# A decoder layer on eight cores: early packs from two DMA queues, eight padding steps, one transfer for the small constants, and a new order table

## The chip, the cores and the metric

The kernel runs on 8 cores of one Trainium2 chip. Each core has TensorE (PE), VectorE (DVE), ScalarE (ACT), GpSimd (POOL) and SyncE (SP), which run their own instruction lists and meet at semaphores. The metric is the device time in microseconds of the slowest core. All cores do the same work on 16 of the 128 sequences each, without exchange.

## The reference

One pre-norm decoder layer on x of 128 x 128 x 256 in float32: self-attention with a 64-wide latent for keys and values and rotary embedding, cross-attention to a context, and a feed-forward layer with one shared expert and 8 routed experts, of which the two likeliest count.

```python
def reference(x, ctx, ...):
    x = x + self_attention(layernorm(x))        # q = x Wq; lat = norm(x Wdkv) * gamma + beta
                                                # k = lat Wuk; v = lat Wuv; rotary(q, k); causal softmax
    x = x + cross_attention(layernorm(x), ctx)  # q = x w1' + b1; k = ctx w2' + b2; v = ctx w3' + b3; out w4' + b4
    h = layernorm(x)
    shared = (silu(h Sg) * (h Su)) Sd
    p = softmax(h router); coef = p where among the two largest of 8, else 0
    routed = sum over e of coef[e] * (silu(h Gate[e]) * (h Up[e])) Down[e]
    return x + shared + routed
```

## The kernel before

A core works in 8 blocks of two sequences (256 tokens). Each block goes through these chains of steps, which the order tables name by letters: I (self-attention input: norm, query projection, rotary, latent, keys, values), S and T (self-attention of the first and the second sequence), K (context: keys and values of the cross-attention), X (norm and query projection of the cross-attention), C and D (cross-attention of the two sequences), F (feed-forward; G in the last block). W is the loading and splitting of the weights, Z the constants and the padding, M a group of 4 warm-up transposes of TensorE. All matrices are split in a high and a low float16 half: ScalarE casts the high half, VectorE or GpSimd subtracts it and writes the low one, TensorE multiplies three products of them.

The weights come in 15 chunks (0 and 1: queries and latent, 2: latent weights, 3 and 4: cross keys and values, 5 and 6: output weights and cross queries, 7 and 8: shared expert, 9 to 14: the experts). Four staging buffers hold them; from chunk 4 on SP waits until VectorE has written the low half of the chunk that held the buffer (L594), and ScalarE casts the high half (L743).

Before a score matmul, queries and keys are packed: per head 96 rows hold the high and low halves in the places that the three products need. This packing is done by DMA from SBUF to SBUF (`pack`, L582 for the self-attention, 12 transfers for queries and 12 for keys of a block: 8 with the high halves, 4 with the low; L586 for the cross-attention, 6 and 6: 4 high, 2 low). Its target tiles `q_packed` and `k_packed` exist twice, for even and odd blocks. Unused rows of `q_packed` must be zero and a column of `values` must be one, which GpSimd's memsets do once (`pad`, L673 and L674).

Each engine executes its steps in the order that its string in the table `ORDER` gives, written out for all blocks. The order is fixed; an instruction that waits holds everything behind it on its engine. SP issues all DMAs: loads, packs, the spreading of the experts' coefficients, and stores.

Names used below: `self_qk_hi` is the cast of the rotated queries or keys (L763), `cross_qk_hi` that of the cross-attention's (L810), `outT` a copy of the attention's output (L840), `probs` the exponentials (L834), `top_score` the row maxima on VectorE (L1060), L1303, L1316, L1318 and L1327 the score matmuls, L1149 all projections, L1191 the warm-up.

Of the kernel before, what the change touches and what calls it, by code (L numbers as in the profile page):

```python
# [7 lines left out]
F32 = mybir.dt.float32  # L8
# [10 lines left out]
P = 128  # L19
BATCH, SEQ, D = 128, 128, 256  # L20
# [10 lines left out]
KT = D // P  # L31
# [33 lines left out]
WIDE_COLS = _at  # L65
LAT = {"k": 0, "v": D}
# [80 lines left out]

def padding_chain():

    return [(PADDING, "constants", 0)] + [(PADDING, "pad", n) for n in range(4)]  # L150

def weight_chain():

    steps = []
    for n in range(len(CHUNKS)):
# [8 lines left out]
          "M": [(WARM, "warm", 0)]}  # L165

def blocks_of(letter):

    if letter in "WZM":  # L170
        return range(1)
    return {"F": range(NBLOCKS - 1), "G": range(NBLOCKS - 1, NBLOCKS)}.get(letter, range(NBLOCKS))
# [9 lines left out]
             "exp", "out_copy", "feature_hi", "router_exp", "tanh", "coef_copy", "split_hi"),  # L182
# [1294 lines left out]
```

## Time and profile before

| | |
|---|---|
| median of 3 runs | 503.28 us (503.04 to 503.72) |
| profiled execution | 501.51 us |
| its span on the slowest core (core 2) | 499.8 us (cores: 492.7 to 499.8) |
| PE busy | 446.6 us (89%), 5532 matmuls |
| DVE busy | 351.9 us (70%) |
| ACT busy | 226.5 us (45%) |
| POOL busy | 233.7 us (47%) |
| DMA packets | 43311, mean 74 GB/s |
| chain by engine | PE 44%, SPq 18%, DVE 14%, POOL 7%, DMA 7% |

The span runs from the first to the last instruction of a core. "SPq" is the queue of SyncE, that is the time in which it issues DMAs; "ACTq" is the same for ScalarE. A busy PE is not a PE at its peak: matmuls overlap, and at the lower of the two clocks the same work counts for more busy time.

### The profile page before, as it was taken

The page shows a single profiled execution, that of the slowest core. Times are in us where ns is not written, and L with a number is a line of the kernel's source. Part 1 is how long each engine was busy: PE and PEld are TensorE (multiplying, and loading weights), DVE is VectorE, ACT ScalarE, POOL GpSimd, SP SyncE. Part 2 cuts the span into 40 slices and gives each one's busy share as a digit, 9 for nine tenths or more (in the row PEclk, how much of TensorE's full clock was granted, in tenths as well). Part 3 has the DMA queues.
Part 4 walks back from the last instruction along what each step waited for, and adds up shares of the span by engine and source line. Part 5 has one row for each costly group of instructions (what it writes and reads, how often), then busy time and mean ns, then how long its engine had stood idle before and what let it go on. Part 6 is the DMA issues. An engine that isn't in the chain of part 4 may idle for free.

```text
span 499.8 us, 13841 instructions; the slowest of 8 cores (492.7 to 499.8 us)
## 1 busy us (share of the span) xinstructions
PE 446.6 (89%) x5532; PEld 390.9 (78%) x5532; DVE 351.9 (70%) x927; ACT 226.5 (45%) x494; POOL 233.7 (47%) x305
## 2 busy tenths in 40 slices
PE   7676767799799989998999999999999998977996
PEld 6565656688688978897888888997888887856884
DVE  5755669898687769686887698657855884578443
ACT  2431636556354535453544554454444543442432
POOL 9432716455146732674266625663246223512664
PEclk9897979899899989999999999999999999999999
DMA  7534554312231122303230223122210121002201
GB/s 190 148 87 116 124 182 119 96 42 58 74 115 48 39 80 74 108 17 75 70 123 22 72 66 112 30 51 68 95 47 0 55 86 34 2 24 85 86 1 42
DMA packets 43311, 37.01 MB, mean 74 GB/s; under 512 B 4848, under 2 KB 40432, under 8 KB 42224
## 3 DMA queue, kind: packets, MB, share of 16 engines
q1 hardware_dynamic: 43248, 36.14, 24.9%
q8 instruction: 43, 0.70, 0.6%
q14 instruction: 20, 0.16, 0.1%
HBM read 21.38 MB, written 2.16 MB: 47 GB/s over the span
## 4 chain that ended last, share of the span: by engine, by line
PE 44%; SPq 18%; DVE 14%; POOL 7%; DMA 7%; issue 6%; ACT 3%; POOLq 0%; DVEq 0%; ACTq 0%
SPq L582 12%; PE gate_up_bank L1149 10%; PE down_bank L1149 5%; SPq L586 5%; PE setup_bank L1149 5%; PE out_bank L1344 4%; PE score_bank L1318 3%; PE score_bank L1316 3%; PE score_bank L1327 3%; DMA q_packed_crosso<-cross_qk_lo 2%; DVE top_score L1060 2%; PE out_bank L1352 2%; PE out_bank L1149 2%; DMA coef_rows<-in_wide 2%; POOL hidden_c L729 1%
## 5 line engine op out<-in xcount | busy, mean ns | idle before, releaser
L1060 DVE TENSOR_REDUCE top_score<-score_bank 128x4 bf16<-128x512 f32 x128 | 86.0, 684 | 33.1 <-PE score_bank L1316 32.7
L734 POOL TENSOR_TENSOR hidden_lo<-hidden_c,hidden_hi 128x256 f16<-128x256 f32 x70 | 47.0, 671 | 88.6 <-ACT hidden_hi L869 87.6
L834 ACT ACTIVATE probs<-score_bank 128x512 f32<-128x512 f32 x100 | 57.5, 596 | 48.2 <-PE score_bank L1327 42.7
L1149 PE MATMUL gate_up_bank<-xT_hi_ffn,wide_hi 128*128 128x256 f16 x280 | 76.5, 273 | 0.3 <-ACT coefT_ffn L862 0.3
L1149 PE MATMUL gate_up_bank<-xT_lo_ffn,wide_hi 128*128 128x256 f16 x280 | 76.3, 273 | 0.0
L1149 PE MATMUL gate_up_bank<-xT_hi_ffn,wide_lo 128*128 128x256 f16 x280 | 76.3, 272 | 0.0
L701 POOL TENSOR_SCALAR_AFFINE_SELECT probs<-probs 128x512 f32<-128x512 f32 x64 | 42.8, 675 | 40.2 <-ACT probs L834 40.0
L729 POOL TENSOR_TENSOR hidden_c<-hidden,coef_rows 128x256 f32<-128x256 f32 x56 | 40.8, 729 | 43.8 <-DVE hidden L1125 41.7
L1115 DVE SCALAR_TENSOR_TENSOR gated<-tanh_sb,gate_up_bank 128x256 f32<-128x256 f32 x70 | 29.2, 417 | 35.3 <-ACT tanh_sb L855 34.7
L869 ACT CAST hidden_hi<-hidden_c 128x256 f16<-128x256 f32 x70 | 28.3, 404 | 45.3 <-POOL hidden_c L729 43.3
L855 ACT ACTIVATE tanh_sb<-gate_up_bank 128x256 f32<-128x256 f32 x70 | 26.8, 383 | 45.6 <-PE gate_up_bank L1149 45.5
L1327 PE MATMUL score_bank<-minus_ident,top_score 128*128 128x128 bf16 x400 | 39.8, 222 | 0.0
L712 POOL TENSOR_TENSOR rotary_parts<-rotary_parts 128x512 f32<-128x512 f32 x16 | 20.7, 1293 | 31.2 <-DVE rotary_parts L984 31.1
L1149 PE MATMUL down_bank<-down_hi,hidden_hi 128*128 128x256 f16 x112 | 30.7, 274 | 1.2 <-POOL hidden_lo L734 1.0
L1316 PE MATMUL score_bank<-k_packed_crosso,q_packed_crosso 96*128 96x128 f16 x256 | 23.9, 222 | 8.7 <-DMA q_packed_crosso<-cross_qk_lo 8.7
L1149 PE MATMUL down_bank<-down_hi,hidden_lo 128*128 128x256 f16 x112 | 30.6, 273 | 0.0
L1149 PE MATMUL down_bank<-down_lo,hidden_hi 128*128 128x256 f16 x112 | 30.5, 272 | 0.0
L1149 PEld LDWEIGHTS gate_up_bank<-xT_hi_ffn,wide_hi 128*128 128x128 f16 x280 | 27.4, 98 | 3.3 <-ACT coefT_ffn L862 0.5
L1149 PEld LDWEIGHTS gate_up_bank<-xT_hi_ffn,wide_lo 128*128 128x128 f16 x280 | 27.4, 98 | 3.3
L1149 PEld LDWEIGHTS gate_up_bank<-xT_lo_ffn,wide_hi 128*128 128x128 f16 x280 | 27.5, 98 | 2.9
L1303 PE MATMUL score_bank<-causal_bf,ident_bf 128*128 128x128 bf16 x256 | 25.7, 225 | 3.3 <-issue 3.3
L1327 PEld LDWEIGHTS score_bank<-minus_ident,top_score 128*128 128x128 bf16 x400 | 27.5, 99 | 0.0
(276 smaller groups left out, 1262.3 us busy)
## 6 DMA issues: line engine op xcount, KB each, us to landing
coef_rows<-coef_scratch_ffn SPq DMA_DIRECT2D x7, 1024.0 KB, 4.9
x_in<-in_x SPq DMA_DIRECT2D x8, 256.0 KB, 2.9
ctxT_in<-in_ctxT SPq DMA_DIRECT2D x16, 128.0 KB, 3.0
x_again<-in_x SPq DMA_DIRECT2D x8, 256.0 KB, 3.1
q_packed_selfo<-self_qk_hi SPq DMA_DIRECT2D x64, 32.0 KB
k_packed_crosso<-cross_qk_hi SPq DMA_DIRECT2D x32, 64.0 KB, 2.5
k_packed_selfo<-self_qk_hi SPq DMA_DIRECT2D x64, 32.0 KB
q_packed_crosso<-cross_qk_hi SPq DMA_DIRECT2D x32, 64.0 KB, 2.6
```

Source lines behind the costliest of these rows:

```text
L582: sp.dma_start(to[r + a * n:r + (a + 1) * n, :, :], src[half * (P // 2):(half + 1) * (P // 2), 2 * what + a, :]).then_inc(packed_sem, 16)
L701: nc.gpsimd.affine_select(out=weights, in_=weights, compare_op=ALU.is_ge, fill=0.0, base=0, pattern=[[0, HG], [1, SEQ]], channel_multiplie ...
L729: nc.gpsimd.tensor_tensor(f.hidden_c[:, n % 2, :], f.hidden[:, n % 2, :], f.coef_rows[:, e, :], ALU.mult).then_inc(f.hidden_scaled.sem, 1)
L734: nc.gpsimd.tensor_tensor(f.hidden_lo[:, n % 2, :], f.hidden_c[:, n % 2, :], f.hidden_hi[:, n % 2, :], ALU.subtract).then_inc(f.hidden_lo_ ...
L834: nc.scalar.activation(probs[s][:, g * HG:(g + 1) * HG, :], bank[:, :].rearrange("p (h q) -> p h q", h=HG), ACT.Exp, scale=SCORE_SCALE).th ...
L855: nc.scalar.activation(f.tanh_sb[:, :], f.gate_up_bank[n % 2][:, 0:T], ACT.Tanh, scale=0.5 / WS).then_inc(f.tanh_done.sem, 1)
L869: nc.scalar.copy(f.hidden_hi[:, n % 2, :], f.hidden_c[:, n % 2, :]).then_inc(f.hidden_hi_done.sem, 1)
L1060: nc.vector.reduce_max(top_score[s][:, heads:heads + HG], banks[0][:, :].rearrange("p (h k) -> p h k", h=HG), AX_X).then_inc(maxed[z][s].s ...
L1115: nc.vector.scalar_tensor_tensor(out=f.gated[:, :], in0=f.tanh_sb[:, :], scalar=1.0, in1=f.gate_up_bank[n % 2][:, 0:T], op0=ALU.add, op1=A ...
L1149: last = mm(dst, a, b, start=(n == 1 and not opened), stop=(closes and n == 3 * len(pairs)), skip_group_check=True)
L1316: last = mm(dst, q, keys, start=(k == 0 and not masks), stop=True, skip_group_check=True)
L1327: last = mm(bank[:, k * SEQ:(k + 1) * SEQ], top_score[s][:, head:head + 1].to_broadcast([P, P]), minus_ident[:, :], start=False, stop=True ...
```

## The change

The diff has five parts. The first two blocks' packs are issued from two queues: of the high halves' transfers (8 in the self-attention, 4 in the cross-attention) ScalarE now issues three quarters (6 and 3) in new steps `pack_hi`, letter P, and SP the rest and the low halves; from block 2 on SP issues all, as before. The four padding steps of two memsets each become eight steps of one, and each reader waits only for its own. Gamma, beta, the four biases and the causal mask lie in one array and one tile and come in one transfer; the rotary table has a semaphore of its own. The order strings of all five engines are new. M occurs 40 times instead of 33.

```diff
+EARLY_PACKS = 2
+EARLY_PACK_ORDER = ((SELF_OUT, QUERIES), (SELF_OUT, KEYS), (CROSS_OUT, KEYS), (CROSS_OUT, QUERIES))
...
+CONSTANT_WIDTHS = (("gamma", 1), ("beta", 1), ("b1", KT), ("b2", KT), ("b3", D), ("b4", D), ("causal", SEQ))
...
+PADS = [(z, half, what) for half in range(2) for z in (SELF_OUT, CROSS_OUT) for what in ("queries", "values")]
...
-    return [(PADDING, "constants", 0)] + [(PADDING, "pad", n) for n in range(4)]
+    return [(PADDING, "constants", 0)] + [(PADDING, "pad", n) for n in range(len(PADS))]
...
     SYNC: (
-        "SWIWWKWIKIIWWKKIWWIIWWKSIWXIIISIXKKFIISIXKFKIFISIXKFKIFISIXKFKFISIXKFFSXKFFXFFGFG"),
+        "WWWIKWWIWIWKWKWKISWIWIKIXISIIIIXFSIKKSIIXIFFKIXKSFIKIFKXIKSIFFKSXIIKFFXFSKFXFFGFG"),
...
+        def by_scalar(b, transfers):
+
+            return 3 * len(transfers) // 4 if b < EARLY_PACKS else 0
...
-                if b < 2:
-
-                    sp.wait_ge(padding_ready, 1 + 2 * ATT.index(z) + b)
+            def pack(b, z, what):
+
+                if b < 2 and what == QUERIES:
+
+                    sp.wait_ge(padding_ready, pads_until(z, b, "queries"))
...
+                    for to, src in transfers[by_scalar(b, transfers) if part == 0 else 0:]:
+                        sp.dma_start(to, src).then_inc(packs_done[what][z].sem, 16)
...
-            for dst, src in ((rotary_sb[:, :, :].rearrange("p a t -> p (a t)"), rotary_table),
-                             (gamma_sb[:, :], gamma), (beta_sb[:, :], beta), (b1_sb[:, :], b1),
-                             (b2_sb[:, :], b2), (b3_sb[:, :], b3), (b4_sb[:, :], b4), (causal_sb[:, :], causal)):
-                sp.dma_start(dst, src).then_inc(constants_loaded, 16)
+            sp.dma_start(constants_sb[:, :], constants).then_inc(constants_loaded, 16)
+            sp.dma_start(rotary_sb[:, :, :].rearrange("p a t -> p (a t)"), rotary_table).then_inc(rotary_loaded, 16)
...
-            def pad(z, half):
-                nc.gpsimd.memset(q_packed[z][half][0:K_ROWS, :, :, :].bitcast(F32), 0.0)
-                nc.gpsimd.memset(values[z][half][:, :, :, :], 1.0).then_inc(padding_ready, 1)
+            def pad(z, half, what):
+                if what == "queries":
+                    nc.gpsimd.memset(q_packed[z][half][0:K_ROWS, :, :, :].bitcast(F32), 0.0).then_inc(padding_ready, 1)
+                else:
+                    nc.gpsimd.memset(values[z][half][:, :, :, :], 1.0).then_inc(padding_ready, 1)
...
+                if kind == "pack_hi":
+                    attention, what = EARLY_PACK_ORDER[n]
+                    if what == QUERIES:
+                        act.wait_ge(padding_ready, pads_until(attention, b, "queries"))
+                    done, k = split_done(attention, what, 0)
+                    act.wait_ge(done.sem, done.at(b, k))
+                    transfers = packed_rows(b, attention, what, 0)
+                    for to, src in transfers[:by_scalar(b, transfers)]:
+                        nc.scalar.dma_start(to, src).then_inc(packs_done[what][attention].sem, 16)
```

How the new order moves instructions is shown at three places. The first is SP's list from the load of chunk 7 on, before (`coef_rows` and `x2_halves` are staging buffers of the chunks, a 0 or 1 behind a packed tile is the even or odd block):

```order
L594 DMA coef_rows<-in_wide 128x776
L582 DMA q_packed_selfo0<-self_qk_hi 8x8x256 x8
L582 DMA q_packed_selfo0<-self_qk_lo 8x8x256 x4
L586 DMA k_packed_crosso0<-cross_qk_hi 16x8x256 x4
L586 DMA k_packed_crosso0<-cross_qk_lo 16x8x256 x2
L582 DMA k_packed_selfo0<-self_qk_hi 8x8x256 x8
L582 DMA k_packed_selfo0<-self_qk_lo 8x8x256 x4
L553 DMA x_in<-in_x 128x2x256
L594 DMA x2_halves<-in_wide 128x776
L594 DMA coef_rows<-in_wide 128x1024
```

and the same stretch of SP now, where six high-half transfers of each self-attention pack are gone to ScalarE:

```order
L629 DMA coef_rows<-in_wide 128x776
L629 DMA x2_halves<-in_wide 128x776
L621 DMA q_packed_selfo0<-self_qk_hi 8x8x256 x2
L621 DMA q_packed_selfo0<-self_qk_lo 8x8x256 x4
L629 DMA coef_rows<-in_wide 128x1024
L621 DMA k_packed_selfo0<-self_qk_hi 8x8x256 x2
L621 DMA k_packed_selfo0<-self_qk_lo 8x8x256 x4
L629 DMA x2_halves<-in_wide 128x1024
L621 DMA k_packed_crosso0<-cross_qk_hi 16x8x256
L621 DMA k_packed_crosso0<-cross_qk_lo 16x8x256 x2
L629 DMA coef_rows<-in_wide 128x1024
```

Chunks 8 to 11 now stand between the packs, and the cross keys behind the self keys.

The second place is ScalarE behind block 0's self-attention, before (`probs` are exponentials):

```order
L840 COPY outT1<-out_bank1 128x512
L840 COPY outT0<-out_bank0 128x512
L754 CAST xT_hi_self<-setup_bank 128x512
L844 CAST headsT_hi<-out_bank1 128x2x128
L844 CAST headsT_hi<-out_bank0 128x2x128
L743 ACTIVATE wide_hi<-x2_halves 128x1024
L763 CAST self_qk_hi<-rotary_parts 128x512
L743 ACTIVATE down_hi<-coef_rows 128x1024
L834 ACTIVATE probs1<-gate_up_bank1 128x512
```

and now:

```order
L778 CAST xT_hi_cross<-down_bank 128x512
L767 ACTIVATE down_hi<-x2_halves 128x1024
L778 CAST xT_hi_self<-setup_bank 128x512
L834 ACTIVATE cross_qk_hi<-down_bank,b1_scaled 128x256 x2
L846 DMA q_packed_crosso0<-cross_qk_hi 16x8x256 x3
L846 DMA q_packed_selfo1<-self_qk_hi 8x8x256 x6
L846 DMA k_packed_selfo1<-self_qk_hi 8x8x256 x6
L867 ACTIVATE probs0<-gate_up_bank0 128x512
```

The next exponentials behind the first self-attention were those of block 1's self-attention; now they are those of block 0's cross-attention, and 15 DMA issues stand ahead of them. TensorE's list is turned in the same way: block 0's cross scores come ahead of block 1's self scores.

The third place is SP in block 4, before, where the cross queries' pack stands behind both self packs of block 6:

```order
L648 DMA coef_rows<-coef_scratch_ffn 128x2048
L582 DMA q_packed_selfo0<-self_qk_hi 8x8x256 x8
L582 DMA q_packed_selfo0<-self_qk_lo 8x8x256 x4
L620 DMA x_again<-in_x 128x2x256
L582 DMA k_packed_selfo0<-self_qk_hi 8x8x256 x8
L582 DMA k_packed_selfo0<-self_qk_lo 8x8x256 x4
L586 DMA q_packed_crosso0<-cross_qk_hi 16x8x256 x4
L586 DMA q_packed_crosso0<-cross_qk_lo 16x8x256 x2
```

and now, ahead of them:

```order
L605 DMA ctxT_in<-in_ctxT 128x2x128 x2
L621 DMA q_packed_crosso0<-cross_qk_hi 16x8x256 x4
L621 DMA q_packed_crosso0<-cross_qk_lo 16x8x256 x2
L621 DMA q_packed_selfo0<-self_qk_hi 8x8x256 x8
L621 DMA q_packed_selfo0<-self_qk_lo 8x8x256 x4
```

## Rows read from the trace of the kernel before

**Rows 1.** Stretches: bounds, length, busy us (instructions) of each engine, PEclk, DMA share, GB/s

```profile
20.00:45.00 25.00, 15.44 (x138) 12.96 (x138) 13.94 (x39) 8.54 (x15) 10.54 (x10) 0.98 0.37 96
...
62.40:73.70 11.30, 6.71 (x41) 5.63 (x42) 6.83 (x12) 4.41 (x7) 0.35 (x1) 0.70 0.55 158
73.70:95.00 21.30, 15.00 (x237) 12.83 (x235) 18.25 (x45) 12.22 (x21) 15.02 (x16) 0.93 0.45 129
95.00:151.20 56.20, 51.83 (x762) 45.87 (x759) 48.07 (x134) 28.42 (x59) 21.09 (x25) 0.97 0.26 73
151.20:205.90 54.70, 52.60 (x662) 46.62 (x663) 41.68 (x114) 25.90 (x59) 27.08 (x36) 0.97 0.25 71
```

**Rows 2.** The page, part 4: the chain that ended last, share by line

```profile
SPq L582 12%; PE gate_up_bank L1149 10%; PE down_bank L1149 5%; SPq L586 5%; PE setup_bank L1149 5%; PE out_bank L1344 4%; PE score_bank L1318 3%; PE score_bank L1316 3%; PE score_bank L1327 3%; DMA q_packed_crosso<-cross_qk_lo 2%; DVE top_score L1060 2%; PE out_bank L1352 2%; PE out_bank L1149 2%; DMA coef_rows<-in_wide 2%; POOL hidden_c L729 1%
```

**Rows 3.** Timeline of SP's queue: start us, length us, engine, line, transfer

```profile
23.53 5.37 SPq L582 DMA_DIRECT2D q_packed_selfo<-self_qk_hi  x8
28.94 2.56 SPq L582 DMA_DIRECT2D q_packed_selfo<-self_qk_lo  x4
...
40.79 2.58 SPq L582 DMA_DIRECT2D k_packed_selfo<-self_qk_lo  x4
...
59.91 0.44 SPq L594 DMA_DIRECT2D x_halves<-in_wide  x1
```

**Rows 4.** Line L582 from 20 to 125 us: ns min/median/max, first and last start

```profile
L582 SPq DMA_DIRECT2D q_packed_selfo<-self_qk_lo x16: 602/614/1506, 28.9 to 109.9; - x16
```

**Rows 5.** Timeline of PE: start us, length us, line, tiles, shape, count [idle before]

```profile
45.15 0.59 PE L1303 MATMUL score_bank<-causal_bf,ident_bf 128*128 128x128 bf16 x4 [3.32 <-issue]
...
73.69 0.39 PE L1303 MATMUL score_bank<-causal_bf,ident_bf 128*128 128x128 bf16 x4
```

**Rows 6.** Timeline of ACT, columns as before

```profile
21.95 0.60 ACT L763 CAST self_qk_hi<-rotary_parts 128x512 f16<-128x512 f32 x1
...
63.66 1.06 ACT L743 ACTIVATE wide_hi<-x_halves 128x1024 f16<-128x1024 f32 x1 [4.40 <-DMA x_halves<-in_wide]
65.03 1.06 ACT L743 ACTIVATE wide_hi<-coef_rows 128x1024 f16<-128x1024 f32 x1 [0.30 <-DMA coef_rows<-in_wide]
65.99 1.06 ACT L840 COPY outT<-out_bank 128x512 f32<-128x512 f32 x2
...
77.40 1.32 ACT L834 ACTIVATE probs<-gate_up_bank 128x512 f32<-128x512 f32 x2
...
83.68 0.84 ACT L810 ACTIVATE cross_qk_hi<-down_bank,b_scaled 128x256 f16<-128x256 f32 x2 [1.16 <-PE down_bank L1149]
```

**Rows 7.** Waits of PE in stretches from 60 to 362 us: total, times, longest

```profile
PE out_bank L1352 <- ACT outT L840: 4.2, 1, 4.2
...
PE score_bank L1316 <- DMA q_packed_crosso<-cross_qk_lo: 3.2, 1, 3.2
...
PE score_bank L1316 <- DMA q_packed_crosso<-cross_qk_lo: 1.8, 1, 1.8
...
PE score_bank L1316 <- DMA q_packed_crosso<-cross_qk_lo: 0.5, 1, 0.5
...
PE score_bank L1316 <- DMA q_packed_crosso<-cross_qk_lo: 1.1, 1, 1.1
```

**Rows 8.** Timeline of DVE, columns as before

```profile
4.77 2.44 DVE L906 TENSOR_SCALAR variance_self<-moments_self 128x2 f32<-128x2 f32 x1
...
10.41 3.34 DVE L914 TENSOR_SCALAR x_in<-x_in,moments_self,rstd_self 128x256 f32<-128x256 f32 x2
...
32.26 0.74 DVE L914 TENSOR_SCALAR x_in<-x_in,moments_self,rstd_self 128x256 f32<-128x256 f32 x2 [1.72 <-POOL rstd_self L682]
...
86.18 0.87 DVE L1028 SCALAR_TENSOR_TENSOR cross_qk_lo<-down_bank,b_scaled,cross_qk_hi 128x256 f16<-128x256 f32 x2
```

**Rows 9.** Timeline of POOL, columns as before

```profile
4.49 1.80 POOL L673 MEMSET q_packed_selfo<- 96x2048 f32 x1
...
10.59 1.81 POOL L673 MEMSET q_packed_crosso<- 96x2048 f32 x1
```

**Rows 10.** The chain in order of time: start us, length us, what

```profile
125.58 2.51 DMA q_packed_crosso<-cross_qk_lo
```

More of the change, by code:

```diff
@@ L65 @@
 WIDE_COLS = _at
+CONSTANT_WIDTHS = (("gamma", 1), ("beta", 1), ("b1", KT), ("b2", KT), ("b3", D), ("b4", D), ("causal", SEQ))
+CONSTANTS = {}
+CONSTANT_COLS = 0
+for _name, _n in CONSTANT_WIDTHS:
+    CONSTANTS[_name] = CONSTANT_COLS
+    CONSTANT_COLS += _n
 LAT = {"k": 0, "v": D}
@@ L164 @@
           "C": attention_chain(CROSS_OUT, 0), "D": attention_chain(CROSS_OUT, 1), "F": ffn_chain(FFN), "G": ffn_chain(LAST_FFN),
-          "M": [(WARM, "warm", 0)]}
+          "P": [(PACK, "pack_hi", n) for n in range(len(EARLY_PACK_ORDER))], "M": [(WARM, "warm", 0)]}
 def blocks_of(letter):
@@ L171, in blocks_of @@
         return range(1)
+    if letter == "P":
+        return range(EARLY_PACKS)
     return {"F": range(NBLOCKS - 1), "G": range(NBLOCKS - 1, NBLOCKS)}.get(letter, range(NBLOCKS))
@@ L540, in setup_of, with split_done, packed_rows @@
             return down_bank if (z, b) in EARLY_SETUP else setup_bank
+        packs_done = {QUERIES: queries_packed, KEYS: keys_packed}
+        def split_done(z, what, part):
+            if z == SELF_OUT:
+                return (rotary_hi_done, rotary_lo_done)[part], 1 + what
+            return ((queries_hi_done, queries_lo_done), (keys_hi_done, keys_lo_done))[what][part], 1
+        def by_scalar(b, transfers):
+            return 3 * len(transfers) // 4 if b < EARLY_PACKS else 0
+        def packed_rows(b, z, what, part):
+            src = ((self_qk_hi, self_qk_lo), (cross_qk_hi, cross_qk_lo))[ATT.index(z)][part]
+            dst = (q_packed, k_packed)[what][z][b % 2]
+            moved = []
+            for place in PLACES[what][part]:
+                for half in range(2):
+                    r = half * ROWS + place * HD
+                    to = dst[:, half, :, :] if what == QUERIES else dst
+                    if z == SELF_OUT:
+                        n = HD // 2
+                        moved += [(to[r + a * n:r + (a + 1) * n, :, :],
+                                   src[half * (P // 2):(half + 1) * (P // 2), 2 * what + a, :]) for a in range(2)]
+                    else:
+                        moved.append((to[r:r + HD, :, :], src[:, 2 * what + half, :]))
+            return moved
         block = ctx_stack.enter_context(nc.Block())
@@ L678, in _ @@
                 if kind == "pad":
-                    pad(ATT[n // 2], n % 2)
+                    pad(*PADS[n])
                 if kind == "rstd":
```

115 lines of the change are left out of this document (46 added, 69 removed).

## The prediction

> **What bounds the kernel now.** I read the stretches first [rows 1], then the chain of waits [rows 2], then the queues of the first 100 us. From 151 us on TensorE is busy nearly without a break; in the first 151 us it is not. In 20 to 45 us it works 15.4 of 25.0 us, part of that warm-up transposes; in 62.4 to 73.7 us 6.7 of 11.3, at a granted clock of 0.70. From 73.7 to 95 VectorE is the fuller one (18.3 of 21.3), and from 95 to 151 TensorE (51.8 of 56.2). So there is much to win ahead of 74 us, and little between 74 and 151, where two engines are nearly full.
>
> The chain says what the early idle time waits for: L582 and L586, the pack transfers issued by SyncE, hold 12% and 5% of the span [rows 2]. This is issue time, not transfer: block 0's query pack, 8 + 4 transfers, holds SP from 23.53 to 31.50, one every 0.66 us (614 ns and a gap, [rows 3, 4]), while the DMA engines are 0.37 busy [rows 1]. SP is in its queue without a break from 23.5 to 45; the key pack's last issue ends at 43.4 and the first scores start at 45.15 [rows 3, 5]. Behind the packs stand the weight chunks: chunk 10 is issued only at 59.91 [rows 3], so ScalarE sits 4.4 us before its cast at 63.66, the next chunk's follows at 65.03, and the outT copies, in order behind them, start at 65.99 [rows 6]; TensorE stands idle 4.2 us for that [rows 7]. The first projection ends and block 1's scores start at 73.69 [rows 5].
>
> **The change, part by part.**
>
> *Memsets.* The variance step takes 2.44 us and the two normalise instructions 3.34 us, where block 1's take 0.74 [rows 8]; both stand beside a memset of 1.8 us on GpSimd [rows 9]. After, seven of the eight memsets come behind rotary_lo of block 0. The normalise then ends at 10.41 + 0.74 = 11.15 instead of 13.75: -2.6 on the way to the first query cast. In a sentence of its own: the Trainium skill (SBUF — State Buffer, "SBUF: two separate sides") says that a two-port VectorE operation and a GpSimd operation lock each other out for a whole instruction; the rows agree, and by the same rule the moved memsets can hold VectorE where they now stand.
>
> *Constants.* Seven small loads become one; some six issues of 0.46 us less, 2.8 us of SP, ahead of the context load and chunk 3. The context cast is not late in the rows I follow, so I count nothing. Its cover is ScalarE's order: chunk 3's cast waits for the turned x anyway.
>
> *First scores.* ScalarE's rotary cast at 21.95 [rows 6] stands behind a chunk cast; after, it is ahead of it: 21.95 - 2.6 - 0.9 = 18.4. ScalarE then has in order: chunk 5, chunk 6 (loaded when chunk 4's low half is done, near 15.9, and here near 20.0, by my estimate), two key casts, the latent pair: 22.7. Six DMA issues. The trace shows none on ScalarE; SP's is 0.61 + 0.05 [rows 4]. Below it, a plain load's 0.44 + 0.05 [rows 3] would give 2.9 us; above it the longest of the row, 1.51, 9 us; I take 0.66, the same kind of transfer, thus 4.0, to 26.7. Then a cast of 512 columns takes 0.60 and a chunk's of 1024 1.06 [rows 6], so one of 776 about 0.85 by proportion: chunk 7 (0.85), rotary, context and values casts (1.8), chunk 8 (0.85) end at 30.2. Six issues: 34.1. The cast of block 1's x (0.6), its low half (0.7) and its query projection (1.3, both estimates from the same timelines) now stand ahead of the first scores: 36.7. SP meanwhile issues its 6 of each pack by 32.7. So the first scores start at 36.7 instead of 45.15: **-8.4**.
>
> *First attention.* From scores to the end of the projection it took 73.7 - 45.15 = 28.5. Gone is the 4.2 us stop for outT: chunks 10 to 12 are now issued between the packs, and land before the exponentials end. Block 2's turn and query projection move behind the projection; of the 6.7 us busy in that stretch at the clock of 0.70 [rows 1] I put 2.5 down to them. ScalarE's early wait for a chunk stays in part; I take 1.0 us less of it. 28.5 - 7.7 = 20.8, so the projection ends at 57.5: **-7.8** more, -16.2 together. If the chunks are late all the same, 4.2 comes back.
>
> *The turned order.* Now comes what is paid. Before, block 1's self-attention scores follow at once at 73.69, its first exponential at 77.40 [rows 5, 6]. After, block 0's cross attention comes first, and its queries need the whole way: residual, norm, turn, projection, casts, pack, landing. Before, 73.69 to the query casts at 83.68 is 10.0; with no score tiles of block 1 between, I take 7.0: 64.5. Casts 0.84 and low half 0.87, two SP issues 1.3, landing 2.5 [rows 10]: scores at 70.0. But ScalarE has 3 + 6 + 6 DMA issues in a row ahead of its next exponential: 65.4 + 15 x 0.66 = 75.3. So the first exponential of the second attention comes at 75.2 instead of 77.40: only **-2.2** is left of 16.2.
>
> What was done by then is more, though: the cross norm with its statistics, two low halves of it (0.87 for one, [rows 8]), the latent statistics and chunk 12's low half. On VectorE's timeline between 75 and 87 us these are 5.5 us, seven groups of 0.35 to 1.2, and VectorE is the full engine there [rows 1]. TensorE has 2.2 us more behind it. I take 4.5 of the 5.5: **-4.5**.
>
> *Later blocks.* Blocks 1 to 5 each have a stop of TensorE for q_packed_crosso, 3.2 us the longest, 1.8, 0.5 and 1.1 in blocks 3 to 5 [rows 7], behind 12 self-attention issues. After, blocks 4 to 6 have the cross pack ahead of the self packs, block 3 has the key pack behind it, blocks 1 and 2 are about as before. Of 1.8 + 0.5 + 1.1 = 3.4 I take **-2.5**. Warm-up grows from 33 to 40 steps, all in gaps.
>
> Sum: -2.2 - 4.5 - 2.5 = -9.2. The profiled execution has 499.8 us of span in 501.5; after it has 490.6 in 492.3. The median of the runs shown, 503.28, is 1.8 above its profiled execution; I predict 494.1. The range of the terms: 4.2 back, 3 either way on the 4.5 (DMA issues on ScalarE at 0.49: 15 x 0.17 = -2.6; at 0.86: +3), 2.5 not coming.
>
> **The rivals.**
>
> *The gain is mostly used up (15%).* The second queue brings little, since the transfers of both share the DMA engines, and the moved memsets hold VectorE once more by 2.6 us as in [rows 8], in 20 to 24 us. The early lead then shrinks from 16.2 to about 9, and the cross chain takes it whole. Left is part of the later blocks' 2.5: about -2, 501.3. Against it stand the 0.37 of DMA share and issue after issue without a gap. For it: the row has issues of 1.51 us where SP met a chunk load [rows 4]. In a sentence of its own: the Trainium skill (DMA: Bandwidth & Descriptors, "Issuing engines are not separate DMA queues") says that more issuing engines save only sequencer time, which is "usually small relative to the DMA itself"; here 7.9 us of issue stand against 2.5 of landing, so I weigh the row more.
>
> *Slower, by ScalarE's queue (12%).* A DMA issue blocks ScalarE as a 0.6 us cast does, 36 of them, and 15 in one row ahead of the exponentials. On the way to the second attention's first exponential stand 12 + 15 = 27 of them. At 1.5 us each, the longest of SP's row [rows 4], instead of 0.66 they cost 22.7 more; the chunk waits that stand there anyway hide some 10 of it by my estimate. -9.2 + 12.7 = +3.5, 506.8. The point from which it decides is 0.66 + (9.2 + 10) / 27 = 1.37 us an issue. VectorE and TensorE then wait for exponentials (chain: ACTq at the pack line). The lower clock after the wait, as the 0.70 of [rows 1], adds to it.
>
> *More (18%).* The middle gets the full 5.5, block 2's stop goes too, and the cross chain's idle time is filled by block 2's work: another 6 to 7, near 487.5.
>
> **How the numbers follow.** Forecast 55%, 494.1, own range 490 to 499. A 0.2% step, about 1 us, is what a measurement of this kernel can tell from none. The used-up case lies at -2 with a spread, so 9 of its 15 points are faster and 6 within 0.2%. Faster 55 + 18 + 9 = 82%, same 6%, slower 12%. Range 487 to 502: it leaves out most of the slower case and some of the "more" case.
>
> **What would show it.** First self-attention scores at 36 to 38 us; ACTq issues at the pack line of 0.6 us each; outT copies without a chunk wait near 53; cross scores of block 0 near 70, first exponential behind them near 75, held by ACTq; the stop for q_packed_crosso gone in blocks 3 to 5 and still there in 1 and 2. The forecast fails if ScalarE's issues are over 1 us, if the first scores start after 40, or if VectorE and TensorE between 75 and 147 us are emptier than between 77 and 151 before.

## The result, and the profile after

The changed kernel takes 506.17 us (median of 20 runs, 503.82 to 519.99), the kernel before beside it 503.97. The ratio is 1.0049, with a 95% interval of 1.0028 to 1.0069: slower by some 2.5 us, where I had forecast 9.2 us faster. It lies outside the range of 487 to 502.
The stretches of [rows 1], now of the changed kernel, with the same columns:

```profile
20.00:45.00 25.00, 16.72 (x136) 14.88 (x135) 16.06 (x22) 8.15 (x13) 11.66 (x10) 0.86 0.58 142
...
73.70:95.00 21.30, 14.90 (x189) 12.79 (x191) 15.00 (x32) 7.59 (x15) 6.89 (x7) 0.76 0.26 59
95.00:151.20 56.20, 51.66 (x752) 44.89 (x745) 45.77 (x125) 27.67 (x58) 23.32 (x31) 1.00 0.34 82
```

From 73.7 to 95 us VectorE now works 15.0 us where it worked 18.2, GpSimd 6.9 for 15.0, and TensorE's granted clock is 0.76 for 0.93. The work that I had counted as "done by then" did leave this stretch, but the stretch did not get shorter: it got emptier. The prediction had named this as a sign against it: from 75 to 147 us TensorE is now busy 85% and VectorE 79% of the time, where from 77 to 151 us they were 87% and 85%.

The starts of two early steps and of blocks' results, each the mean over the eight cores of the profiled execution, read from the timelines of TensorE and VectorE. The last column is the last block's result. A single profile moves by some us from run to run, so the steps between columns say more than one column alone. The profiled execution of the kernel before (501.5 us) lies 2.5 us under its median, that of the changed kernel (506.6) near its own:

| kernel | first scores | first values | result 0 | result 3 | result 4 | last |
|---|---|---|---|---|---|---|
| before | 44.1 | 58.9 | 179.3 | 337.4 | 387.3 | 493.0 |
| after | 42.0 | 57.9 | 181.2 | 340.5 | 395.2 | 498.6 |

The kernel starts its attention 2.1 us earlier, has lost that and 1.9 more by block 0's result, and loses another 4.8 between the results of blocks 3 and 4 (54.7 us there, 49.9 before). Behind result 4 it is 2.3 us quicker than before (103.4 for 105.7). Three places had to be explained.

**First place: the way to the first scores.** VectorE's timeline, block 1's normalise, and GpSimd's, beside it:

```profile
31.46 5.92 DVE L947 TENSOR_SCALAR x_in<-x_in,moments_self,rstd_self 128x256 f32<-128x256 f32 x2
```

```profile
31.39 1.15 POOL L718 TENSOR_TENSOR ctxT_lo<-ctxT_in,ctxT_hi 128x512 f16<-128x512 f32 x1
32.48 1.80 POOL L696 MEMSET q_packed_selfo<- 96x2048 f32 x1
34.22 0.95 POOL L698 MEMSET values_selfo<- 128x1024 f32 x1
35.12 1.80 POOL L696 MEMSET q_packed_crosso<- 96x2048 f32 x1
```

The same instruction took 0.74 us in [rows 8]. It now ends at 37.38, 0.46 us behind the last of four GpSimd instructions that ran back to back. TensorE stands for it (start, length, and in brackets the idle time with what ended it), and its first scores come at 43.25:

```profile
37.43 1.12 PE L1191 MATMUL setup_bank<-ident,x_in 128*128 128x128 f32 x4 [5.79 <-DVE x_in L947]
...
43.25 0.39 PE L1336 MATMUL score_bank<-causal_bf,ident_bf 128*128 128x128 bf16 x4
```

**Second place: the turned order.** TensorE's last matmul of the first attention's projection and its first cross scores of block 0, then ScalarE's queue and the exponential behind it:

```profile
64.97 0.27 PE L1182 MATMUL out_bank<-wide_hi,headsT_lo 128*128 128x256 f16 x1
...
79.76 0.40 PE L1349 MATMUL score_bank<-k_packed_crosso,q_packed_crosso 96*128 96x128 f16 x4 [2.68 <-DMA q_packed_crosso<-cross_qk_hi]
```

```profile
74.54 2.35 ACTq L846 DMA_DIRECT2D q_packed_crosso<-cross_qk_hi  x3
76.98 3.93 ACTq L846 DMA_DIRECT2D q_packed_selfo<-self_qk_hi  x6
80.95 3.89 ACTq L846 DMA_DIRECT2D k_packed_selfo<-self_qk_hi  x6
84.95 0.60 ACT L867 ACTIVATE probs<-gate_up_bank 128x512 f32<-128x512 f32 x1 [10.49 <-issue]
```

These are the 15 issues, 0.65 us each in the rows of six and 0.78 in the row of three. The projection ends at 65.24 (forecast 57.5), the cross scores start at 79.76 (70.0), and the exponential at 84.95 (75.2). In the mean over the cores the projection ends 8.2 us earlier than in the kernel before (64.5 for 72.7), but the first exponential behind it, then of block 1's self-attention, now of block 0's cross-attention, comes 8.4 us later (84.3 for 75.9).

**Third place: between blocks 3 and 4.** TensorE's waits from 325 to 380 us, and then SyncE's queue, ScalarE and GpSimd around them:

```profile
PE down_bank L1182 <- POOL hidden_lo L758: 4.4, 1, 4.4
```

```profile
309.55 0.57 SPq L653 DMA_DIRECT2D x_again<-in_x  x1
333.15 2.50 SPq L621 DMA_DIRECT2D q_packed_crosso<-cross_qk_hi  x4
335.69 1.83 SPq L621 DMA_DIRECT2D q_packed_crosso<-cross_qk_lo  x2
337.63 5.24 SPq L621 DMA_DIRECT2D q_packed_selfo<-self_qk_hi  x8
342.92 3.33 SPq L621 DMA_DIRECT2D q_packed_selfo<-self_qk_lo  x4
346.36 5.21 SPq L621 DMA_DIRECT2D k_packed_selfo<-self_qk_hi  x8
351.61 3.40 SPq L621 DMA_DIRECT2D k_packed_selfo<-self_qk_lo  x4
355.12 2.49 SPq L621 DMA_DIRECT2D k_packed_crosso<-cross_qk_hi  x4
357.66 1.24 SPq L621 DMA_DIRECT2D k_packed_crosso<-cross_qk_lo  x2
358.94 0.59 SPq L674 DMA_DIRECT2D out_x<-result  x1
359.57 0.47 SPq L665 DMA_DIRECT2D coef_scratch_ffn<-coefT_ffn  x1
361.70 0.33 SPq L670 DMA_DIRECT2D coef_rows<-coef_scratch_ffn  x1
```

```profile
310.35 0.61 ACT L787 CAST self_qk_hi<-rotary_parts 128x512 f16<-128x512 f32 x1
...
354.74 0.26 ACT L895 COPY coefT_ffn<-gate_up_bank 16x128 f32<-16x128 f32 x1
```

```profile
367.83 0.72 POOL L753 TENSOR_TENSOR hidden_c<-hidden,coef_rows 128x256 f32<-128x256 f32 x1 [8.03 <-issue]
```

SyncE stands for 23 us, from 310.1 to 333.15, at the wait of a cross query pack, while the self query pack behind it in its order has the source of its high half since 310.96. Then it issues 26 us of transfers without a break. The feed-forward's coefficients are ready at 355.0 and go out at 359.57, behind all of that. GpSimd multiplies by them at 367.83, and the chain ends in TensorE's 4.4 us. The stop is there on all eight cores (2.3 to 4.9 us). The stops for q_packed_crosso of [rows 7] in these blocks are indeed gone; this one came for them.

### The profile page after: what moved, and what is told of

Its sections match the earlier page's. It is cut to its first block, busy times and chain, and to the rows that moved or that the text cites. A ratio compares the mean times of both kernels' runs of the same rounds, so it can differ in the third digit from the quotient of the medians.

```text
span 504.8 us, 13891 instructions; the slowest of 8 cores (498.1 to 504.8 us)
## 1 busy us (share of the span) xinstructions
PE 452.2 (90%) x5560; PEld 391.9 (78%) x5560; DVE 354.3 (70%) x927; ACT 223.4 (44%) x494; POOL 230.7 (46%) x305
## 3 DMA queue, kind: packets, MB, share of 16 engines
q10 hardware_dynamic: 3456, 1.57, 1.4%
## 4 chain that ended last, share of the span: by engine, by line
PE 40%; DVE 21%; POOL 12%; issue 9%; SPq 7%; ACT 5%; DMA 5%; ACTq 1%; POOLq 0%; DVEq 0%
PE gate_up_bank L1182 10%; SPq L621 6%; PE down_bank L1182 5%; PE setup_bank L1182 5%; PE score_bank L1349 3%; POOL hidden_c L753 3%; DVE top_score L1093 3%; PE score_bank L1351 3%; PE out_bank L1377 2%; POOL hidden_lo L758 2%; PE score_bank L1360 2%; PE out_bank L1182 2%; PE score_bank L1336 2%; DVE gated L1148 2%; DVE x_in L947 2%
## 5 line engine op out<-in xcount | busy, mean ns | idle before, releaser
L758 POOL TENSOR_TENSOR hidden_lo<-hidden_c,hidden_hi 128x256 f16<-128x256 f32 x70 | 46.9, 670 | 91.9 <-ACT hidden_hi L902 90.8
L867 ACT ACTIVATE probs<-score_bank 128x512 f32<-128x512 f32 x100 | 58.7, 596 | 47.3 <-PE score_bank L1360 37.6
L1182 PE MATMUL gate_up_bank<-xT_hi_ffn,wide_lo 128*128 128x256 f16 x280 | 77.5, 277 | 0.0
L1182 PE MATMUL gate_up_bank<-xT_lo_ffn,wide_hi 128*128 128x256 f16 x280 | 77.4, 277 | 0.0
L725 POOL TENSOR_SCALAR_AFFINE_SELECT probs<-probs 128x512 f32<-128x512 f32 x64 | 41.5, 662 | 40.1 <-ACT probs L867 40.0
L1148 DVE SCALAR_TENSOR_TENSOR gated<-tanh_sb,gate_up_bank 128x256 f32<-128x256 f32 x70 | 29.2, 417 | 43.3 <-ACT tanh_sb L888 43.2
L1349 PE MATMUL score_bank<-k_packed_crosso,q_packed_crosso 96*128 96x128 f16 x256 | 25.5, 229 | 4.3 <-DMA q_packed_crosso<-cross_qk_hi 2.7
L873 ACT COPY outT<-out_bank 128x512 f32<-128x512 f32 x32 | 18.6, 585 | 17.8 <-PE out_bank L1377 17.8
```

The costliest lines, as they stand in the source:

```text
L725: nc.gpsimd.affine_select(out=weights, in_=weights, compare_op=ALU.is_ge, fill=0.0, base=0, pattern=[[0, HG], [1, SEQ]], channel_multiplie ...
L758: nc.gpsimd.tensor_tensor(f.hidden_lo[:, n % 2, :], f.hidden_c[:, n % 2, :], f.hidden_hi[:, n % 2, :], ALU.subtract).then_inc(f.hidden_lo_ ...
L867: nc.scalar.activation(probs[s][:, g * HG:(g + 1) * HG, :], bank[:, :].rearrange("p (h q) -> p h q", h=HG), ACT.Exp, scale=SCORE_SCALE).th ...
L1148: nc.vector.scalar_tensor_tensor(out=f.gated[:, :], in0=f.tanh_sb[:, :], scalar=1.0, in1=f.gate_up_bank[n % 2][:, 0:T], op0=ALU.add, op1=A ...
L1182: last = mm(dst, a, b, start=(n == 1 and not opened), stop=(closes and n == 3 * len(pairs)), skip_group_check=True)
L1349: last = mm(dst, q, keys, start=(k == 0 and not masks), stop=True, skip_group_check=True)
```

## The experiments

Ratios are to the kernel before, timed on the same chip; 0.01 is 5.0 us. Kernels named e stand on the changed kernel, kernels named c take parts of the change apart.

### e1: the memsets in GpSimd's idle stretches

```diff
 POOL (Z is a memset, I a step of the self input, K of the context)
-"ZIKIIIZZZIIIKZZZTIIISZKS..."
+"ZIZZKIIIZZZZIIIKTIIISZKS..."
```

> Five of the memsets stand in GpSimd's idle stretches (two behind block 0's rstd, four behind its first rotary split), none beside block 1's normalise; the rest is the changed kernel. Theory A (back-to-back GpSimd work holds VectorE's one instruction): block 1's normalise takes 0.7 to 1.9 us, not 5.9, and the first scores of the slowest core start 4 to 5 us earlier, near 38.5 to 39.5 us in place of 43.3; the whole kernel gains 1 to 4 us of 506.2 if the later stages pass it on. Rival (the normalise is long for another reason, the load of block 1's rows or the matmuls' clock): it stays at 5 to 6 us and the time within 0.5 us. Second rival (a gain, but used up by the ScalarE queue's transfers behind 74 us): first scores earlier by 4 us, the time the same within 1 us.

Measured: 502.83 us, ratio 0.9984 (0.9956 to 1.0012). Block 1's normalise and GpSimd beside it:

```profile
31.66 1.57 DVE L947 TENSOR_SCALAR x_in<-x_in,moments_self,rstd_self 128x256 f32<-128x256 f32 x2
```

```profile
31.59 1.16 POOL L718 TENSOR_TENSOR ctxT_lo<-ctxT_in,ctxT_hi 128x512 f16<-128x512 f32 x1
```

With one GpSimd instruction beside it the same normalise takes 1.57 us, and again ends 0.5 us behind it. First scores come at 37.6 in the mean (42.0 in the changed kernel), on core 6 at 37.21. So it is GpSimd's work that holds it, and the place is worth 3.3 us of the kernel's time (0.0065 of the ratio; the two intervals, 0.9956 to 1.0012 and 1.0028 to 1.0069, are apart).

The kernel before showed the same at block 0: its normalise, 10.41 to 13.75 us in [rows 8], ends 0.47 us behind the last of two memsets, the one of [rows 9] and this one right behind it:

```profile
12.33 0.95 POOL L674 MEMSET values_crosso<- 128x1024 f32 x1
```

The normalise is two instructions. Their shortest, median and longest time in ns in the changed kernel, on core 6 and then on core 7, are:

```profile
L947 DVE TENSOR_SCALAR x_in<-x_in,moments_self,rstd_self x2: 395/2999/5603, 31.5 to 37.0; 128x256 f32<-128x256 f32 x2
L947 DVE TENSOR_SCALAR x_in<-x_in,moments_self,rstd_self x2: 1967/2914/3860, 31.4 to 35.2; 128x256 f32<-128x256 f32 x2
```

On seven of the eight cores the first one waits through all four GpSimd instructions (5.60 to 5.62 us) and the second takes 0.40. On core 7 the first gets in ahead of the last memset and the second waits for that one. The sum is about the same (5.75 us). In the kernel before, at block 0, it got in between two memsets on six of the eight cores, so a gap can let VectorE in, but need not.

### e2: block 1's packs by SyncE alone

```diff
-EARLY_PACKS = 2
+EARLY_PACKS = 1
```

and the four P steps of block 1 leave ScalarE's row.

> Block 1's packs are issued by SyncE alone, as in the kernel before; ScalarE keeps its share for block 0. Theory A (the twelve issues of block 1's self attention stand on ScalarE ahead of the exponentials): the first exponential of the second attention starts 4 us or more earlier than 84.95 us, the idle time of 10.5 us ahead of it falls under 6, and block 0's result comes 2 to 4 us earlier; the whole kernel 1 to 4 us below 506.2. Rival (TensorE's order and clock set that stage, not the issues): the exponential moves, but block 0's result stays within 1 us. Second rival (SyncE then is late with block 2's loads): block 0's result later by 1 us or more.

Measured: 508.55 us, ratio 1.0089 (1.0056 to 1.0122). My theory fell: it is not faster, if anything 2 us slower (the two intervals overlap). ScalarE's timeline on core 4:

```profile
74.62 1.90 ACTq L846 DMA_DIRECT2D q_packed_crosso<-cross_qk_hi  x3
81.54 0.60 ACT L867 ACTIVATE probs<-gate_up_bank 128x512 f32<-128x512 f32 x1 [7.01 <-PE gate_up_bank L1360]
...
85.09 0.60 ACT L867 ACTIVATE probs<-gate_up_bank 128x512 f32<-128x512 f32 x1 [2.45 <-PE gate_up_bank L1360]
```

With the twelve issues gone, ScalarE waits for TensorE instead, 7.0 and then 2.4 us. In the mean over the cores the first exponential comes 2.1 us behind the cross scores in place of 5.1, but block 1's self scores start 13.1 us behind them in both kernels. That is the rival's reading: the exponential moves and the stage does not. TensorE has the lower clock there, in this kernel (core 4, two stretches of 7 us):

```profile
77.00:84.00 7.00, 3.09 (x32) 2.47 (x28) 4.66 (x14) 1.10 (x2) 3.95 (x4) 0.75 0.22 37
84.00:91.00 7.00, 6.61 (x60) 6.15 (x61) 6.14 (x8) 3.15 (x6) 1.43 (x2) 0.52 0.21 54
```

A granted clock of 0.52 is the level of 1.2 GHz for nearly the whole stretch; it came after TensorE's wait for the cross queries' pack (3.09 of 7.0 us busy). How much of the 13.1 us is due to that clock no run shows. The issues on ScalarE did not set the pace of this stage. What the issues on SyncE cost instead I can bound only: block 0's result stands at 182.1 in the mean, 104.3 us behind the cross scores, where it was 102.0.

### e3: two pairs of steps of SyncE turned back

```diff
 SYNC (X the cross query pack, I the self query pack, K key packs or loads)
-"...FKXIKSIFFKSXIIKFF..."
+"...FKIXKSIFFKSIXIKFF..."
```

> In two later blocks SyncE's self query pack stands ahead of the cross query pack again, nothing else is changed. Theory A (SyncE waits 23.6 us for the cross queries with a ready pack behind them, then issues 22 us of packs in a row, and the coefficients of the feed-forward stand behind those): the coefficient transfer of block 3 starts within 1 us of its copy on ScalarE, not 4.8 us behind, the 4.4 us stop of TensorE for hidden_lo goes under 1 us, and the kernel gains 2 to 5 us. Rival (the stop is hidden work, the pace of these blocks is set by TensorE's row of instructions): the stop goes and the time stays within 1 us of 506.2.

Measured: 499.82 us, ratio 0.9923 (0.9892 to 0.9954): 6.4 us faster than the changed kernel, and faster than the one before. The coefficients now go out when they are ready (core 0):

```profile
315.82 5.24 SPq L621 DMA_DIRECT2D q_packed_selfo<-self_qk_hi  x8
...
352.45 0.59 SPq L674 DMA_DIRECT2D out_x<-result  x1
357.58 0.35 SPq L665 DMA_DIRECT2D coef_scratch_ffn<-coefT_ffn  x1
```

```profile
357.30 0.26 ACT L895 COPY coefT_ffn<-gate_up_bank 16x128 f32<-16x128 f32 x1
```

The stop for hidden_lo is no longer among TensorE's waits of 325 to 380 us, and from result 3 to result 4 it takes 49.6 us again (340.1 to 389.7). This was the largest single loss of the change, and larger than the 2 to 5 us that I expected of it. Which of the two pairs of steps gives how much was not separated. One detail stays open: result 2 comes 1.3 us later than in the changed kernel (287.8 against 286.5), in one profile each. In e3's profile TensorE waits for exponentials near 260 us on seven cores, for 0.4 to 2.7 us; in e13 below, with the same order of SyncE, only one core does, for 0.3.

### e123 and e13: together

e123 has the edits of e1, e2 and e3, e13 those of e1 and e3.

> The three edits together. If the three losses add up in time: 4 to 10 us below 506.2, so 496 to 502, at or below the kernel before (504.0). If the turned order itself costs the 2 to 3 us that block 0 is late, and the later stop is the only real loss: 502 to 504. If none of them sets the end: 505 to 507.

> The memsets placed early and SyncE's two steps turned, block 1's packs left shared. If the packs of block 1 by SyncE alone cost 2.4 us here as they did alone: 495 us against the 497.4 of all three. If the three are not additive and the pads' gain is what is passed on: 497 to 498. Rival (the gain of the pads is lost in block 0 as before): 499 to 500.

Measured: all three 497.38 us, ratio 0.9884 (0.9851 to 0.9918); without e2's edit **494.85 us, ratio 0.9812 (0.9788 to 0.9836)**. Twice, alone and here, e2's edit costs: 0.0040, with intervals that overlap, and here 0.0072, with intervals apart. The pads and SyncE's steps together give 0.0237 against the changed kernel, a little more than their 0.0065 + 0.0126. This version beats both kernels, by 9.5 us and 12 us. Its cores lie from 488.8 to 493.9 us, and its rows of results are 177.6, 335.0 and 384.6 for blocks 0, 3 and 4.

### e4: nothing of GpSimd's beside block 1's normalise

The diff is against e13.

```diff
 POOL
-"ZIZZKIIIZZZZIIIKTIIISZKS..."
+"ZIZZKIIIZZZZIIKITIIISZKS..."
```

> The pads placed early and SyncE's steps turned, and block 1's context split on GpSimd one step ahead of its rstd, so that nothing of GpSimd's stands beside block 1's normalise. The normalise goes from 1.56 to 0.74 us by the reading that GpSimd's work holds it. The rstd comes 1.2 us later for it, so the first scores move by under 1 us either way, ratio 0.979 to 0.983.

Measured: ratio 0.9829 (0.9796 to 0.9862), the same as e13 within the intervals.

```profile
32.80 0.74 DVE L947 TENSOR_SCALAR x_in<-x_in,moments_self,rstd_self 128x256 f32<-128x256 f32 x2 [0.16 <-POOL rstd_self L706]
```

So the instruction takes 0.74 us with no neighbour on GpSimd, 1.57 with one, 5.92 with four. In the mean over the cores the rstd ends 0.7 us later and the normalise is 0.8 us shorter, so nearly nothing is won.

### c1 and c5: the constants, and the memsets, in the old order

c1 is the change's code with the old order on every engine and SyncE alone (EARLY_PACKS = 0, each old memset step as its two halves). With the one transfer of constants it also has the rest of the new code: the rotary table's own semaphore, and readers that wait only for their own memset. c5 is c1 with the memsets placed:

```diff
 POOL
-"ZZZZIZZZZKIIIKIIIIII..."
+"ZIZZZKIIIZZZZKIIIIII..."
```

> The changed kernel's code with the order of the kernel before on every engine: constants in one transfer, all packs by SyncE, each old memset step as its two halves in the old places. It prices the constants edit alone. My forecast charged it at 0: within 0.5 us of the kernel before (504). Rival (fewer transfers ahead of the first weight chunks): up to 2 us faster.

> The old order with one queue and one transfer of constants (502.9 us, ratio 0.994), and the memsets moved: one ahead of block 0's rstd, three behind it, four behind its first rotary split. It prices the forecast's first term (2.6 us). If block 0's normalise is freed and its gain passed on as forecast: first scores 2 to 3 us earlier than 45.0 and the time 1 to 2.6 us lower, ratio 0.989 to 0.992. If the gain is used up by other waits ahead of the first scores (SyncE's packs in a row): the normalise is short, first scores within 1 us, ratio within 0.002 of 0.994.

Measured: c1 502.92 us, ratio 0.9944 (0.9918 to 0.9969); c5 500.18, 0.9911 (0.9876 to 0.9945). I had put the constants at nothing; with the two smaller parts they are worth 2.8 us by the times (1.6 to 4.1 by the interval). The profile does not show me where: first scores at 45.0 and the last result at 493.8 are no earlier than before, but the two profiled executions (502.4 and 501.5 us) do not differ by the 2.8 us either. That stays open. In c5 block 0's normalise is short again:

```profile
9.67 0.73 DVE L947 TENSOR_SCALAR x_in<-x_in,moments_self,rstd_self 128x256 f32<-128x256 f32 x2
```

In c1 it takes 3.58 us. First scores come at 43.2 for 45.0, result 0 at 177.5 for 180.5, and the ratio falls by 0.0033 (1.7 us), which two overlapping intervals do not prove. It agrees with my -2.6 in direction and about in size.

### c2 and c6: the second queue in the old order

c2 is c1 with block 0's packs shared (P steps on ScalarE behind latent_hi, values_copy twice and queries_hi). c6 has the cross keys' transfers one pack earlier, right behind the self queries' (and the table EARLY_PACK_ORDER lists them second).

```diff
 SCALAR, c2 against c6 (P is a pack's share)
-"WWWZIKWWWIKWIPKWIIPPIKIW..."
+"WWWZIKWWWIKWIPPKWIIPIKIW..."
```

> As the last, and block 0's packs shared with ScalarE's queue (three quarters of the high transfers), still in the old order. If the second queue alone is worth what my forecast said of the packs, the first scores come 3 us or more earlier than with one queue and the time is 2 to 5 us under the kernel before. If the memsets beside the first normalise and the order hold it back: under 1 us. If ScalarE's issues (7 to 8 us in all, 12 of them ahead of the first exponentials) cost more than they give: 0.5 to 2 us slower than with one queue.

> The old order with two queues for block 0 as in c2, but ScalarE's three transfers of the cross keys go out 10 us or more earlier, ahead of its self keys. Theory A (c2 lost 7 us because a cast on ScalarE waited 6.8 us for its own late transfers to land): that wait falls under 2 us, first scores at 43 to 47 us in place of 53.5, ratio 0.985 to 1.000. Rival (any issue of transfers on ScalarE in this order costs, since casts stand behind them): first scores at 48 us or later, ratio above 1.003.

Measured: c2 510.36 us, ratio 1.0113 (1.0072 to 1.0155), first scores at 53.5; c6 504.44, 0.9971 (0.9941 to 1.0000), first scores at 46.9. ScalarE in c2:

```profile
38.10 1.89 ACTq L846 DMA_DIRECT2D k_packed_crosso<-cross_qk_hi  x3
40.03 0.59 ACT L778 CAST xT_hi_self<-setup_bank 128x512 f16<-128x512 f32 x1 [5.45 <-issue]
47.38 0.84 ACT L834 ACTIVATE cross_qk_hi<-down_bank,b_scaled 128x256 f16<-128x256 f32 x2 [6.76 <-DMA k_packed_crosso<-cross_qk_hi]
```

The cast of block 1's cross keys overwrites the tile from which ScalarE's own three transfers read. It waits 6.8 us for them to land, and TensorE 6.2 behind it. The chain shows the last of the three (start, and length from issue to landing):

```profile
39.38 7.90 DMA k_packed_crosso<-cross_qk_hi
```

It took 7.9 us to land, where the median of this pack's transfers is 3.3. SyncE's share of the same pack had been issued at 27.2 us; at 37.9 to 40.9 SyncE issued five loads. With ScalarE's three a pack earlier the wait is gone and 7 us come back. The cost of c2, 8.5 us against c1, was beyond every case that I had written down. In c6, even then, the queue gives nothing in this order: 0.9971 against c1's 0.9944, with overlapping intervals. Both c2 and c6 share block 0's packs only.

### c3 and c4: the new order without the second queue

c3 is the changed kernel, c4 is e13, both with EARLY_PACKS = 0 and no P step.

> The changed kernel with its new order and no share for ScalarE: all packs by SyncE. If the new order is made for two queues, the first scores come 3 to 5 us later than in the changed kernel and the time is 1 to 5 us above 506.2. If the queue is worth nothing by itself: within 1 us of 506.2.

> The kernel with the pads placed early and SyncE's steps turned (ratio 0.981 of the kernel before), with all packs by SyncE again. Theory A (the second queue is worth 2 to 6 us once the rest is in order): ratio 0.985 to 0.995, first scores 3 to 6 us later than the 37.0 us mean of its two-queue twin. Rival (the order and the pads carry all of the gain, the queue nothing): ratio within 0.002 of 0.981.

Measured: c3 509.50 us, ratio 1.0089 (1.0053 to 1.0125); c4 502.24, 0.9947 (0.9922 to 0.9973). So in the mended order the second queue is worth 0.0135, 6.8 us, with intervals far apart (c4 against e13's 0.9788 to 0.9836). Block 1's share of this is the 0.0072 of e13 against e123, which leaves 0.0063, 3.2 us, to block 0's. In the change as it came the queue is worth 0.0040, and the intervals overlap. There I had expected first scores 3 to 5 us later without it; they come at 41.2 in c3 and at 42.0 in the changed kernel. In c3 block 1's normalise is held for 5.93 us too. First scores stand at 40.9 in c4 and 37.0 in e13, result 0 at 183.5 and 177.6: the queue gives 3.9 us ahead of the first scores and 2.0 more behind them.

## Why the prediction was wrong

- **Memsets, first half: right.** Block 0's normalise takes 0.73 us and ends near 10.5; its query cast starts at 17.24 (forecast 18.4).
- **Memsets, second half: the step that failed first.** I moved seven memsets and followed one consequence, at the place they left. Where they went I put the hold into a rival, at 2.6 us and at 20 to 24 us, and gave the forecast nothing. Three of them stood beside block 1's normalise at 32 to 37 us and, with the context split ahead of them, held it for 5.2 us more (by e1 the split alone costs 0.8). The Trainium skill (SBUF — State Buffer, "SBUF: two separate sides") says that a two-port VectorE operation and a GpSimd operation lock each other out for a whole instruction. The trace agrees, and more: 5.92 us over four GpSimd instructions in a row, and on seven of eight cores the gaps between these did not let VectorE in. GpSimd's new order, which I had, reads "...IIIKZZZ...": block 1's rstd, its context split and three memsets in a row. The price stood in [rows 8] and GpSimd's timeline: the normalise lasts as long as the row of memsets beside it, not one memset's 1.8 us, and the sum needed a second place.
- **First scores: forecast 36.7, came at 43.25** on core 6, in the mean 42.0: -2.1 where I had -8.4. With the memsets out of the way they come at 37.2 on the same core and 37.6 in the mean (e1). So the rest of the term's working, SyncE's and ScalarE's shares side by side, comes near, though the first six issues took 4.88 us and not 4.0.
- **First attention: forecast -7.8, came to -6.1.** From the first scores to the end of the projection it takes 22.5 us in the mean where it took 28.6 (22.0 and 28.7 on the slowest cores), and the outT copy no longer waits for a chunk. The gain lies behind the values: from scores to values it takes 15.9 us where it took 14.8. In the mended order (e13) that part takes 17.3 (37.0 to 54.3) and the whole 23.9, so an early start is partly used up; on what, no run isolates.
- **The turned order: its row of instructions right, what it hangs on wrong.** ScalarE's 15 issues stood in a row as forecast, but at 74.5 to 84.8 us, 9 us later than I had them. Of the 9.7 us by which the second attention's first exponential missed its forecast on core 6, 6.5 were there at the first scores, 1.2 came in the first attention and 2.0 between the projection and the cross scores (14.5 us for 12.5). In the mean that exponential came 8.4 us later than before, not 2.2 earlier. Taking twelve issues away gained nothing (e2), so their price was no term of the end. The queries' chain of residual, norm, turn, projection and pack comes ahead of it at the same length everywhere: values to cross scores take 21 us in after, e1, e3 and e123 alike.
- **"Work done by then", -4.5: it came, and could not make up for the rest.** From that exponential to block 0's result it takes 96.9 us in the mean where it took 103.4, so -6.5. But the stretch ahead of it, full before by [rows 1], was emptied by the new order (VectorE 15.0 for 18.2) and the clock fell to 0.76. From the values to result 0 it takes 123.3 us, before 120.4. At result 0 the terms give +1.9 where I had -6.7. I had named an emptier middle as what would refute me, and it did.
- **Later blocks, -2.5: right in what goes, wrong in what comes.** The stops for q_packed_crosso went, but from result 0 to result 3 the kernel takes 159.3 us where it took 158.1. To price the turn I looked only at the pack that moved ahead, not at what moved behind it on SyncE. The new stops cost 4.4 and 1.8 us on core 6, and e3 gives 6.4 us back. This is the largest term that I missed: the wait of what stands behind the moved pack was put at nothing.
- **Constants, 0: missed by 2.8 us** with the two smaller parts of c1, to the good, place unknown. That the prediction named 2.8 us of SyncE's issues there is the same number, and no run shows that it is the same thing.
- **The rivals.** "Used up" named the memsets' hold and put 2.6 us on it; the hold was 5.2, elsewhere, and the lead was lost behind it too. "Slower by ScalarE's queue" has a time near the measured one, 506.8, by luck: issues took 0.65 us in the full rows, 0.78 and 0.81 in two others, not 1.37 or more, and e2 and c3 show no gain from taking it away. The queue was the part that paid (c4 against e13).

The account against the kernel before, in us at 5.04 for 0.01: changed kernel +2.5, of which memsets beside block 1's normalise +3.3 and SyncE's two pairs of steps +6.4 (12.0 together, by e13). What is left is the -9.5 of e13, near the -9.2 of the forecast by luck: by block 0's result e13 leads by 1.7 us (177.6 for 179.3), not 6.7, 2.8 are c1's, and the rest lies in the later blocks.

## What to carry to other kernels

An instruction that is moved has a price at its old place and at its new one. Look up, in the new order, what stands beside it on the other engines, and for a queue what stands behind it. An in-order queue whose head waits for a late producer turns ready transfers into a backlog, and the small transfer at its end pays: put the pack that is ready first, and the one that waits last.
A faster part shows its gain only where the order passes it on. A second queue for the packs of two blocks was worth 6.8 us in one order. For block 0 alone it was worth 3.2 us there, nothing in another order, and cost 7 us more where an engine waited for its own transfers before it could overwrite their source.

## What the runs showed of the hardware

- VectorE's normalise (two TENSOR_SCALAR instructions, f32, 128x256 in all) takes 0.74 us alone, 1.57 beside one GpSimd instruction and 5.92 beside four back to back. It then ends some 0.46 us behind the last of them. In the gaps between them it got in on one core of eight; between the memsets of the kernel before, at block 0, on six.
- Memsets did not stretch every VectorE instruction: on core 6 of the changed kernel a weight's low half (SCALAR_TENSOR_TENSOR, two inputs in SBUF, 128x768) takes 0.95 us at 19.2 and 0.96 at 21.5, beside three memsets, and 0.95 at 37.3 (128x776) with GpSimd idle. Beside a GpSimd instruction that reads SBUF one of the two waited: the low half of 128x1024 takes 2.21 us at 53.1, where the context split (1.16 us) started 0.02 us ahead of it, and 1.22 alone at 40.2. At 59.7 it started first and took 1.22, and GpSimd's rotary step took 2.34 in place of 1.27.
- A DMA issue on ScalarE costs what it costs on SyncE, about 0.65 us for these pack transfers (5.24 for eight on SyncE, 3.93 and 3.89 for six on ScalarE), and 0.81 in ScalarE's first row of six.
- A pack transfer lands 2.3 to 7.9 us after its issue, 3.3 in the median, in c2's `k_packed_crosso`. The 7.9 is the one that ScalarE's cast waited for.
